# A fourth staging buffer for weight units, and signs half a slot behind the rounding

### What does this kernel compute?

```python
xn = layernorm(x)                                     # x: 4 x 8192 x 1024, float32
# attention branch
h = xn @ W1 + b1                                      # 1024 -> 2048
a, g = split(h, 2)
conv = depthwise_conv15(a * sigmoid(g), softmax(conv_shared_weight))
attn = conv @ W2 + b2                                 # 1024 -> 1024
# feed-forward branch
act_quant(x)    = clip(round(x * s), -128, 127) / s,  s = 127 / max|x| per token
weight_quant(w) = clip(round(w * s), -1, 1) / s,      s = 1 / mean|w| over the whole matrix
h = act_quant(xn) @ weight_quant(w1).T                # 1024 -> 4096
h = silu(depthwise_conv3(h))
ffn = act_quant(h) @ weight_quant(w2).T               # 4096 -> 1024
out = x + attn + ffn
```

### Which lines change?

The staging ring gets a fourth buffer: unit u now waits for unit u - 4, and not u - 3, to be done. Its 4 KB per partition come from the tables that make the convolution filters at the start (`csw`, `b1f`, `b1h`, `wbf`, `cmx`), which now lie where the later tile `xb` lies; its first load, in slot 6, therefore waits for the stored rows of b1 as well. On ScalarE, the signs of the two units that VectorE rounds in the first half of a slot move to the end of that slot, and the signs of the two that it rounds at the end move to the first half of the next slot. VectorE's program keeps its order.

```diff
--- before.py
+++ after.py
@@ -144,7 +144,7 @@
     xnb = place("A", "xnb", [128, 2, D], BF16)
     nb = place("A", "nb", [128, 2, D], BF16)
     xnT = place("A", "xnT", [128, 2, KC, 128], BF16)
-    stg = place("A", "stg", [128, 3, D])
+    stg = place("A", "stg", [128, 4, D])
     W1 = place("A", "W1b", [128, KC, E2], BF16)
     nTs = place("A", "nTs", [128, 2, KC, 256], BF16)
     sg = place("A", "sg", [128, 2, 512])
@@ -152,6 +152,12 @@
     xglu = place("A", "xglu", [128, 8, D], BF16)
     convT = place("A", "convT", [128, KC, TG], BF16)
     W2 = place("A", "W2b", [128, KC, D], BF16)
+    top["A2"] = top["A"]
+    csw = place("A2", "csw", [128, H, KW])
+    b1f = place("A2", "b1f", [H, 3, 128])
+    b1h = place("A2", "b1h", [H, 3, 128], BF16)
+    wbf = place("A2", "wbf", [128, H, KW], BF16)
+    cmx = place("A2", "cmx", [128, H])
     xb = place("A", "xb", [128, 3, D])
     b2b = place("A", "b2b_c", [128, D])
     Tm = place("A", "Tm", [128, H, TB], BF16)
@@ -164,11 +170,6 @@
     qsp = place("A", "qsp", [128, 16])
     qsb = place("A", "qsb", [128, 6], BF16)
     rmean = place("A", "rmean", [128, 2])
-    csw = place("A", "csw", [128, H, KW])
-    b1f = place("A", "b1f", [H, 3, 128])
-    b1h = place("A", "b1h", [H, 3, 128], BF16)
-    wbf = place("A", "wbf", [128, H, KW], BF16)
-    cmx = place("A", "cmx", [128, H])
 
     nTg = place("B", "nTg", [128, 2, KC, TG], BF16)
     M = place("B", "M", [128, D])
@@ -202,7 +203,7 @@
     b1d = sem("b1_split_dve")
     b1t = sem("b1_rows_stored")
     b1l = sem("b1_rows_loaded")
-    uld = [sem(f"unit_loaded{i}") for i in range(3)]
+    uld = [sem(f"unit_loaded{i}") for i in range(4)]
     uda = sem("unit_done_act")
     udd = sem("unit_done_dve")
     und = sem("unit_rounded_dve")
@@ -265,8 +266,8 @@
         @block.sync
         def _(S):
             def load_unit(u):
-                if u >= 3:
-                    w = u - 3
+                if u >= 4:
+                    w = u - 4
                     if on_act(w):
                         S.wait_ge(uda, act_units(w) + 1)
                     else:
@@ -283,7 +284,7 @@
                         src = w1T_h[(i // 4) * 128:(i // 4 + 1) * 128, (i % 4) * D:(i % 4 + 1) * D]
                     else:
                         src = w2T_h[(i - 32) * 128:(i - 31) * 128, :]
-                S.dma_start(out=stg[:, u % 3, :], in_=src).then_inc(uld[u % 3], 16)
+                S.dma_start(out=stg[:, u % 4, :], in_=src).then_inc(uld[u % 4], 16)
 
             def load_x(t):
                 S.dma_start(out=xr[:, t % 4, :], in_=x_h[t * 128:(t + 1) * 128, :]).then_inc(xld[t % 4], 16)
@@ -410,15 +411,15 @@
                     if i == 0:
                         A.wait_ge(mset, 3)
                     A.wait_ge(und, i + 1)
-                    A.activation(dst, stg[:, u % 3, :], Act.Sign, bias=nmg[:], saturate=False).then_inc(uda, 1)
+                    A.activation(dst, stg[:, u % 4, :], Act.Sign, bias=nmg[:], saturate=False).then_inc(uda, 1)
                     return
-                A.wait_ge(uld[u % 3], 16 * (u // 3 + 1))
+                A.wait_ge(uld[u % 4], 16 * (u // 4 + 1))
                 if u < U_W2:
-                    A.activation(W1[:, u // 2, (u % 2) * D:(u % 2 + 1) * D], stg[:, u % 3, :],
+                    A.activation(W1[:, u // 2, (u % 2) * D:(u % 2 + 1) * D], stg[:, u % 4, :],
                                  Act.Copy).then_inc(uda, 1)
                 else:
                     c = u - U_AB
-                    A.activation(stg[:, u % 3, :], stg[:, u % 3, :], Act.Abs,
+                    A.activation(stg[:, u % 4, :], stg[:, u % 4, :], Act.Abs,
                                  accum_out=qab[:, c:c + 1]).then_inc(uda, 1)
 
             def sqrt_pair(p):
@@ -475,6 +476,8 @@
                 A.dma_start(out=xr[:, t % 4, :], in_=x_h[t * 128:(t + 1) * 128, :]).then_inc(xld[t % 4], 16)
 
             def load_xb(i):
+                if i == 0:
+                    A.wait_ge(b1t, 16)
                 if i >= 3:
                     A.wait_ge(rst[i % 3], 16 * (i // 3))
                 A.dma_start(out=xb[:, i % 3, :], in_=x_h[i * 128:(i + 1) * 128, :]).then_inc(xbl[i % 3], 16)
@@ -532,8 +535,11 @@
             sqrt_pair(0)
             for t in range(-2, 37):
                 units = [u for u in (range(0, 8) if t == -2 else range(8, 16) if t == -1 else slot_units(t))
-                         if on_act(u)]
-                half = (len(units) + 1) // 2
+                         if on_act(u) and u < U_TN]
+                early_units, late_units = units[:(len(units) + 1) // 2], units[(len(units) + 1) // 2:]
+
+                early_units += [u for u in slot_units(t - 1)[2:] if u >= U_TN]
+                late_units += [u for u in slot_units(t)[:2] if u >= U_TN]
                 if t % 2 == 0 and 2 <= t + 2 < NT:
                     if t >= 0:
                         sqrt_pair((t + 2) // 2)
@@ -565,7 +571,7 @@
                         silu(n // 2 - 1)
                 if t + 2 < NT:
                     normal_bf16(t + 2)
-                for u in units[:half]:
+                for u in early_units:
                     unit(u)
                 if 0 <= t < NT:
                     sigmoid(2 * t + 1)
@@ -581,7 +587,7 @@
                         silu(n // 2 - 1)
                 if 0 <= t + 1 < NT and (t % 2 == 0 or t + 1 == NT - 1):
                     store_nT(t + 1)
-                for u in units[half:]:
+                for u in late_units:
                     unit(u)
             store_r(31)
 
@@ -648,8 +654,8 @@
             V.tensor_copy(b1h[:, 2, :], b1f[:, 0, :]).then_inc(b1d, 1)
 
             def unit(u):
-                st = stg[:, u % 3, :]
-                V.wait_ge(uld[u % 3], 16 * (u // 3 + 1))
+                st = stg[:, u % 4, :]
+                V.wait_ge(uld[u % 4], 16 * (u // 4 + 1))
                 if u < U_W2:
                     V.tensor_copy(W1[:, u // 2, (u % 2) * D:(u % 2 + 1) * D], st).then_inc(udd, 1)
                 elif u < U_AB:
```

### What does the profiler show before the change?

The page is one execution under the profiler, slowest core; times in us unless marked ns, Lnnn a source line. Parts: engine busy times, 40 slices in busy tenths (PEclk is TensorE's granted clock), DMA queues, the critical chain, the costliest instruction groups (busy, mean ns, idle before and its releaser), DMA issues.

```text
span 1771.1 us, 23605 instructions; the slowest of 8 cores (1756.9 to 1771.1 us)
## 1 busy us (share of the span) xinstructions
PE 1430.9 (81%) x7273; PEld 639.7 (36%) x7397; DVE 1225.0 (69%) x1834; ACT 865.0 (49%) x1290; POOL 349.7 (20%) x163
## 2 busy tenths in 40 slices
PE   0567887868686769859998988989989979889787
PEld 0223343333333324323443433433434434334333
DVE  4356666665556544888778878877877887887790
ACT  3356465565655554552652743644634625625501
POOL 0000110210101011022124033052051061061062
PEclk9888998988898988989999999999999999999989
DMA  8986876565655471200101111021021021011011
GB/s 239 165 213 217 261 258 216 190 218 190 211 191 189 157 218 63 95 24 1 48 25 58 38 54 59 7 72 48 1 72 48 1 72 48 0 48 48 1 48 60
DMA packets 79393, 184.74 MB, mean 104 GB/s; under 512 B 14227, under 2 KB 39075, under 8 KB 79270
## 3 DMA queue, kind: packets, MB, share of 16 engines
q1 hardware_dynamic: 42006, 124.60, 22.4%
q10 hardware_dynamic: 37264, 58.64, 11.0%
HBM read 140.35 MB, written 42.86 MB: 103 GB/s over the span
## 4 chain that ended last, share of the span: by engine, by line
PE 39%; DVE 26%; issue 15%; ACT 9%; DMA 8%; ACTq 2%; DVEq 1%; SPq 0%; POOLq 0%; POOL 0%
PE pb L1047 17%; PE pb L997 14%; DVE h L788 4%; DVE h L791 4%; PE pb L983 4%; DVE n2T L902 3%; DMA stg<-W 3%; DVE h L895 3%; DMA stg<-fw1t 3%; PE pb L947 2%; DVE bst L672 2%; ACT h L516 2%; DMA stg<-fw2t 2%; ACT eo L600 1%; DVE tc L708 1%
## 5 line engine op out<-in xcount | busy, mean ns | idle before, releaser
L1047 PE MATMUL pb<-q,n2T 128*128 128x512 fp8e4 x2048 | 494.7, 393 | 54.9 <-DVE n2T L902 48.8
L997 PE MATMUL pb<-nTg,q 128*128 128x512 bf16 x1979 | 462.8, 380 | 37.3 <-DVE h L791 30.6
L516 ACT ACTIVATE h<-pb,cb,cw 128x512 f32<-128x512 f32 x256 | 194.6, 772 | 270.7 <-PE pb L997 266.8
L1047 PEld LDWEIGHTS pb<-q,n2T 128*128 128x128 bf16 x2048 | 202.5, 100 | 325.1 <-issue 110.9
L997 PEld LDWEIGHTS pb<-nTg,q 128*128 128x128 fp8e4 x2048 | 195.7, 98 | 289.4 <-issue 75.4
L788 DVE SCALAR_TENSOR_TENSOR h<-pb,cw,h 128x511 f32<-128x511 f32 x256 | 191.1, 746 | 125.2 <-ACT HL L520 123.9
L947 PE MATMUL pb<-W1b,xnT 128*128 128x512 bf16 x1014 | 259.1, 411 | 6.8 <-issue 6.2
L791 DVE SCALAR_TENSOR_TENSOR h<-pb,cw,h 128x510 f32<-128x510 f32 x256 | 191.6, 748 | 27.0 <-DVE h L788 0.5
L379 POOL TENSOR_TENSOR h<-h,s2b 128x1024 f32<-128x1024 f32 x64 | 180.4, 2849 | 133.4 <-ACT s2b L591 133.4
L360 POOL TENSOR_TENSOR xb<-xb,b2b_c 128x1024 f32<-128x1024 f32 x32 | 79.9, 2518 | 641.4 <-DMA xb<-xin 641.4
L525 ACT ACTIVATE h<-h 128x1024 f32<-128x1024 f32 x128 | 135.4, 1058 | 121.8 <-DVE h L806 105.4
(11 more groups left out here) (102 smaller groups left out, 1025.8 us busy)
## 6 DMA issues: line engine op xcount, KB each, us to landing
stg<-fw1t SPq DMA_DIRECT2D x64, 512.0 KB, 5.0
stg<-fw2t SPq DMA_DIRECT2D x64, 512.0 KB, 5.2
xb<-xin ACTq DMA_DIRECT2D x32, 512.0 KB, 6.7
scr_r<-xb ACTq DMA_DIRECT2D x32, 512.0 KB, 3.5
rr<-scr_r SPq DMA_DIRECT2D x32, 512.0 KB, 4.8
out<-eo SPq DMA_DIRECT2D x32, 512.0 KB, 3.3
xr<-xin ACTq DMA_DIRECT2D x29, 512.0 KB, 6.0
stg<-W SPq DMA_DIRECT2D x24, 512.0 KB, 6.4
```

The costliest lines, as they stand in the source:

```text
L516: A.activation(h2[:, n % NSL, :], bank[:], Act.Identity, bias=cb[:, c:c + 1], scale=cw[:, c, 2:3])
L997: ins = T.matmul(bank[:], q1[:, k, c * 128:(c + 1) * 128], nTg[:, g % 2, k, :], start=(k == 0), stop=(k == KC - 1))
L1047: ins = T.matmul(pb[3 + 2 * i + b][:], n2T[:, hc, tt:tt + 128], q2[:, hc, b * 512:(b + 1) * 512], start=(hc == 0), stop=(hc == HCN - 1))
```

### What were the times without the change?

| | |
|---|---|
| time, median of 3 runs | 1773.44 us (1773.18 to 1776.14) |
| the profiled execution's own time | 1772.69 us |
| its span on the slowest core | 1771.1 us (all cores 1756.9 to 1771.1) |
| TensorE matmul busy | 1430.9 us, 81% |
| VectorE busy | 1225.0 us, 69% |
| ScalarE busy | 865.0 us, 49% |
| GpSimd busy | 349.7 us, 20% |
| load of one unit of feed-forward weights (512 KB), issue to landing, median | 5.0 and 5.2 us |
| share of the chain that ended last, DMA into `stg`, all three sources | 3% + 3% + 2% |

### What was predicted before the run?

In both feed-forward weight stages no engine is full; hand-overs between in-order engines set the slot. Sum: 1773.4 - 22 (means) - 50 (signs) = 1701 us, range 1670 to 1738.

### What happened to the run time?

Run time went down by 4.6%.

The changed kernel takes 1692.07 us (median of four, 1688.42 to 1695.48) against 1773.44 us for the kernel before (1773.18 to 1776.14): a ratio of 0.9535, 95% interval 0.9517 to 0.9552, or 81.4 us less. Some executions fall in a slower state; one of the kernel before (1868.82 us, with which its median would be 1774.79 us) and one of a later run (1807.53 us) are left out of all times here.

What follows compares the result with a forecast made beforehand.

Steps and rivals of the forecast that it cites:

- The term of the signs: Stage of the weights' signs: signing half a slot later finds VectorE's rounding done; taken as 50 us saved.
- Loads in the stage of the means: Stage of the means: ScalarE waits 30.8 + 28.0 us for loads; a fourth buffer starts each one unit earlier, saving 22 us.
- Nearly all of ScalarE's 99.6 us of waiting for the rounding goes: Stage of the signs: ScalarE's 99.6 us of waits in 36 places for VectorE's rounding nearly all go; 50 us taken.
- The bound from TensorE's work: Stage of the signs: TensorE's own work leaves at most 82 us to gain.
- The strongest way to the other side: Stage of the signs: VectorE stands about 3 us before rounding in each of 32 half slots; 96 us, time about 1775 us.
- What was said to stay: The start, bound by DMA, and everything after the 720th microsecond stay as they were.

### Why was the prediction right?

The change was forecast to save 72 us, 22 in the stage of the weights' means and 50 in that of their signs, and to leave the rest as it was. It saved 81.4 us (ratio 0.9535, interval 0.9517 to 0.9552). In the two traces core 2, the slowest of both, gained 5 us at the start, 16 us in the means and 65 us from slot 15 to the last sign (a slot is the time of one block of 128 tokens, and the signs begin in slot 16), and lost 2 us after that; on cores 1 and 5 the means gave 20 and 22 us and the signs 62 and 63 us. Both mechanisms were right. The term of the signs was sized 12 to 15 us too low, and on core 2 that of the means 6 us too high, so part of the nearness of the sum there is luck.

**The main cause.** In the stage of the signs, ScalarE's program asked for the sign of a unit (512 KB of weights) right after VectorE's rounding of it, and stood 96.2 us for that (34 waits), with the sigmoids that VectorE needed next and the copies that TensorE needed queued behind. Signing half a slot later took these waits down to 0.7 us, VectorE's waits for the sigmoid from 95.4 to 30.3 us and TensorE's waits for the copies of the convolution's output from 51.1 to 15.2 us; the stage, from slot 17 to the last sign, went from 292.2 to 231.9 us. This is the larger part, 60 of the 84 us of span. It needs both parts of the change. With the fourth buffer alone the waits stayed (92.3 us) and the stage lost 9.5 us. With the later signs alone on three buffers it lost 23.5 us, since VectorE then stood 53.3 us for loads. Together they gave 60.3 us, 27 us more than the sum of the two on this core, 32 and 35 us more on cores 1 and 5.

**Loads in the stage of the means: held.** ScalarE waited 58.8 us for loads there, and the forecast was that loads started one unit earlier would take part of it away and save 22 us. 19.4 us of these waits were left, and slots 3 to 14 became 16 us shorter on core 2, 20 and 22 us on cores 1 and 5. The fourth buffer alone gave 14 to 22 us in these slots, and the later signs alone gave nothing there. With the buffer alone the kernel took 1745.79 against 1771.35 us. The Trainium skill, in "Perfetto Trace Analysis", section "Optimization Strategy", says that the same gap repeating through a stretch, on the engine that should be saturated, can mean too little memory for the next tile. Read for ScalarE, which is not saturated here, the trace agrees for the means, where the gaps ended with a load. It does not for the signs, where 34 gaps of 2.8 us on average and 7.1 us at most ended with another engine's instruction and a spare buffer alone hardly touched them.

**Nearly all of ScalarE's 99.6 us of waiting for the rounding goes: held.** The step from there to 50 us was the one that was sized too low: the stage gave 62 to 65 us on the three cores. The bound from TensorE's work (at most 82 us) was not reached either: 199 us of TensorE work stand in the 232 us that are left. One thing works with the gain: the granted clock of TensorE in this stage rose from 0.85 to 0.96 of 2.4 GHz, that is, less of it ran at 1.2 GHz, while TensorE stood busy in 86% of the stage and not in 73%. From slot 15 to the last sign, with the same work (1494 and 1493 weight loads), TensorE's busy time fell from 242.7 us (1467 matmuls recorded) to 226.8 us (1494 recorded), and the time in which it stood idle from 85.6 to 36.4 us. So some 16 of the 65 us show in TensorE's own work and 49 us in waiting that is gone; how much of the 65 us is owed to the clock was not separated.

**The strongest way to the other side: the mechanism was real, the fourth buffer keeps it small.** The prediction feared that buffers held half a slot longer would make VectorE wait about 3 us for loads in each of 32 half slots, 96 us in all, and put that case at about 1775 us. This price does not follow from its own sum: 96 us on top of the forecast 1701 us would be 1797 us, and 96 us in place of the gain of the signs alone would leave the 22 us of the means, 1751 us. With four buffers VectorE waited 9.7 us in all, at most 2.4 us at once. With three it waited 53.3 us, up to 5.1 us at once, 18 times and each time for the second unit of a half slot. Even that kernel, 1754.58 us, was faster than the one before (ratio 0.9899): the waits for loads came in place of 71 us of ScalarE's waits, not on top of them. So the later signs win even without the buffer, though only by 1.0%. The forecast's feared case did not see that the two waits replace each other, and neither did the time of 1790 us that was expected of that kernel.

**Dose.** With four buffers and only the signs of a slot's first half moved, 61.5 us of ScalarE's waits for rounding remained and the kernel took 1718.0 us, between the buffer alone (1745.79) and the whole change (1692.07). Time followed these waits in every four-buffer run: 92.3, 61.5 and 0.7 us of waits go with stages of 282.7, 258.3 and 231.9 us.

**What was said to stay.** The start, up to slot 3, was to stay as it was, being bound by DMA. DMA is busy for 0.93 of it before and 0.94 after, and it became 5 us shorter on core 2, 2 and 4 us on cores 1 and 5, a term that the forecast put at nothing. All that follows the last sign, above all the feed-forward phase, takes 1106.8 us before and 1108.9 us after.

### What carries over to other kernels?

When an in-order engine consumes what another engine makes in the same half step, look at how long it stands and at what is queued behind it: here taking away 96 us of standing, with a buffer to make room for it, gave some 60 us of time, in a stage where every engine had been below 75% busy. Let the consumer lag by half a step, and count the buffers that the lag holds: two units waiting for their signs left one free place in a ring of three, and the fourth buffer raised what the lag brought from 23.5 to 60.3 us. Judge a new wait against the one that it replaces, not against zero.

### What was not expected of the hardware?

VectorE's rounding of a unit takes 0.75 us, two of them 1.41 us, except where GpSimd adds the bias to `xb` at the same time. Timeline of the kernel before, GpSimd and then VectorE:

```profile
387.86 7.85 POOL L360 TENSOR_TENSOR xb<-xb,b2b_c 128x1024 f32<-128x1024 f32 x3 [41.27 <-DMA xb<-xin]
```

```profile
388.08 5.42 DVE L662 TENSOR_SCALAR stg<-stg,rmean 128x1024 f32<-128x1024 f32 x2
397.53 1.41 DVE L662 TENSOR_SCALAR stg<-stg,rmean 128x1024 f32<-128x1024 f32 x2
```

And of the kernel after:

```profile
420.86 7.89 POOL L361 TENSOR_TENSOR xb<-xb,b2b_c 128x1024 f32<-128x1024 f32 x3 [31.31 <-DMA xb<-xin]
```

```profile
422.63 3.90 DVE L668 TENSOR_SCALAR stg<-stg,rmean 128x1024 f32<-128x1024 f32 x2
427.05 2.25 DVE L726 TENSOR_SCALAR xc<-xc,tc 128x1024 f32<-128x1024 f32 x1
...
430.14 1.41 DVE L668 TENSOR_SCALAR stg<-stg,rmean 128x1024 f32<-128x1024 f32 x2
```

Two roundings took 5.42 and 3.90 us beside the additions and 1.41 us a few microseconds later; the quantization L726, 0.74 us elsewhere, took 2.25 us. The Trainium skill, in "SBUF — State Buffer", section "Who interferes with whom", says that a VectorE `tensor_scalar` in a two-port mode and a GpSimd instruction exclude each other for a whole instruction, and the trace agrees: one addition takes about 2.5 us, and the slowed instructions end late by up to about that much each. That these roundings run in such a mode no run shows by itself. In both kernels it struck a pair of roundings three times in the stage of the signs, once in four slots (5.2 to 5.4 us for the pair before, 3.6 to 4.2 us after); taking the additions away was not tried.
